# Six stages from the int8 feed-forward to the second softmax attention, put in one block without barriers

**Profiler page.** One profiled execution on the slowest core, in us unless ns is written; L12 is line 12 of the kernel. 1 busy time (PEld: TensorE's weight loads), 2 busy tenths in 40 slices (PEclk: granted clock), 3 DMA queues, 4 the chain that ended last, 5 costly groups with the idle time before them and its releaser, 6 DMA issues.

```text
span 3282.1 us, 78570 instructions
## 1 busy us (share of the span) xinstructions
PE 2945.8 (90%) x24633; PEld 2215.6 (68%) x24646; DVE 2780.9 (85%) x9101; ACT 2342.4 (71%) x7540; POOL 2319.9 (71%) x3111
## 2 busy tenths in 40 slices
PE   6639998289667999599999999999999999999998
PEld 5526775167435777477777777777777777777776
DVE  4369997599898998698898989898999889898987
ACT  3275665878796666477777777777777777777776
POOL 1179997565687666377777777777777777777777
PEclk7559998589678999799999999999999999999999
DMA  3000000022000110300000000000000000000000
GB/s 107 19 10 17 16 17 8 17 74 72 5 1 17 29 31 28 114 21 8 7 9 9 7 8 8 9 8 8 7 9 9 8 7 9 9 8 8 8 8 5
DMA packets 133086, 63.73 MB, mean 19 GB/s; under 512 B 20544, under 2 KB 132288, under 8 KB 132672
## 3 DMA queue, kind: packets, MB, share of 16 engines
q1 hardware_dynamic: 132672, 58.70, 6.3%
HBM read 41.82 MB, written 8.45 MB: 15 GB/s over the span
## 4 chain that ended last, share of the span: by engine, by line
PE 57%; ACT 1%; DVE 1%; POOL 0%; DMA 0%; issue 0%; SPq 0%; POOLq 0%; ACTq 0%; DVEq 0%
PE ps_sw_a L2173 23%; PE ps_sw_d L2173 21%; PE ps_sw_w L2219 4%; PE ps_sw_w L2206 3%; PE ps_sw_s L2188 2%; PE ps_sw_s L2230 2%; PE ps_sw_m L2195 1%; ACT sw_scaled L1914 0%; PE ps_sw_m L2181 0%; DVE sw_v_part L2069 0%; DMA sw_v<-in_L_ffn_v_w 0%; ACT sw_probs L1963 0%; DVE sw_v_low L2008 0%; ACT sw_v_high L1969 0%; PE ps_sw_w L2236 0%
## 5 line engine op out<-in xcount | busy, mean ns | idle before, releaser
L1914 ACT ACTIVATE sw_scaled<-ps_sw_a,sw_gate_o 128x128 f32<-128x128 f32 x2048 | 620.3, 447 | 254.1 <-PE ps_sw_a L2173 248.2
L1914 ACT ACTIVATE sw_scaled<-ps_sw_a,sw_gate_v 128x128 f32<-128x128 f32 x2048 | 597.4, 448 | 194.4 <-PE ps_sw_a L2173 192.7
L2069 DVE SCALAR_TENSOR_TENSOR sw_o_part<-ps_sw_d,sw_gate_o,sw_o_part 128x128 f32<-128x128 f32 x1920 | 554.9, 338 | 63.2 <-PE ps_sw_d L2173 60.5
L1841 POOL TENSOR_TENSOR sw_v_pair<-sw_v_part,sw_scaled 128x256 f32<-128x256 f32 x512 | 382.1, 746 | 156.0 <-DVE sw_v_part L2069 98.9
L2069 DVE SCALAR_TENSOR_TENSOR sw_v_part<-ps_sw_d,sw_gate_v,sw_scaled 128x128 f32<-128x128 f32 x1024 | 303.7, 337 | 122.1 <-PE ps_sw_d L2173 104.7
L1867 POOL TENSOR_TENSOR sw_o_rest<-sw_o_rest,sw_scaled 128x256 f32<-128x256 f32 x384 | 285.4, 743 | 157.9 <-ACT sw_scaled L1914 120.8
L2069 DVE SCALAR_TENSOR_TENSOR sw_v_part<-ps_sw_d,sw_gate_v,sw_v_part 128x128 f32<-128x128 f32 x1024 | 304.1, 337 | 0.0
L1870 POOL TENSOR_TENSOR sw_o_rest<-sw_o_rest,sw_scaled 128x256 f32<-128x256 f32 x384 | 282.6, 736 | 30.1
L1846 POOL TENSOR_TENSOR sw_v<-sw_v_pair 128x128 f32<-128x128 f32 x512 | 243.8, 476 | 40.1
L985 POOL TENSOR_TENSOR at_key_wide<-at_keyT,c_half_heads 128x1024 f32<-128x1024 f32 x128 | 242.6, 1895 | 4.2 <-ACT at_keyT L1082 4.2
L2173 PE MATMUL ps_sw_a<-sw_v_high,sw_xT_high 128*128 128x512 f32 x512 | 234.6, 458 | 8.2 <-DVE sw_v_low L2008 8.2
(11 more groups left out here) (337 smaller groups left out, 8584.4 us busy)
## 6 DMA issues: line engine op xcount, KB each, us to landing
at_ctxT<-ctx_T SPq DMA_DIRECT2D x128, 64.0 KB, 1.8
re_values<-in_ctx SPq DMA_DIRECT2D x128, 64.0 KB, 2.4
x<-in_x SPq DMA_DIRECT2D x16, 256.0 KB, 3.4
l_ctx<-in_ctx SPq DMA_DIRECT2D x16, 256.0 KB, 3.0
re_ctx<-in_ctx SPq DMA_DIRECT2D x16, 256.0 KB, 3.2
scratch_x<-x SPq DMA_DIRECT2D x64, 64.0 KB, 1.9
sw_x<-scratch_x SPq DMA_DIRECT2D x64, 64.0 KB, 1.9
sw_x_res<-scratch_x SPq DMA_DIRECT2D x64, 64.0 KB, 1.8
```

Of the source, the lines that this page charges most:

```text
L1841: pool.tensor_tensor(v_pair[:, h % 2], v_part[:, h], scaled[:, h % 4, 2:4], ALU.add)\
L1914: act.activation(scaled[:, h % 4, e], ps_a[h % 2][:, e], ACT.Copy, scale=gates[:, s, h, HALF_E + e:HALF_E + e + 1]).then_inc(a_scaled[kind ...
L2069: dve.scalar_tensor_tensor(out=acc[:, e % 2], in0=ps_d[h % 2][:, e], scalar=gates[:, s, h, e:e + 1], in1=before, op0=ALU.mult, op1=ALU.add ...
```

**Old kernel.**

- time, median of 3 runs: 3280.29 us
- the profiled execution's own time: 3283.84 us
- its span in the trace: 3282.1 us
- busy: PE, DVE, ACT, POOL: 2945.8, 2780.9, 2342.4, 2319.9 us
- mean granted clock of TensorE: 0.923 of full speed

**Task.**

```python
# x, context: 128 sequences x 64 tokens x 128 features, float32; 16 heads of 8, except the last stage
x = x + gate * lag_attention(x, ctx)              # top lags of a correlation
x = x + gate * int8_matmul(layernorm(x), rhs)     # ff0: rows quantised to int8, 128 -> 128
x = x + gate * softmax_attention(layernorm(x), ctx)   # at1: causal, padding mask
x = x + gate * int8_matmul(layernorm(x), weight)      # ff1: the same, with ternary weights
x = x + gate * retention(layernorm(x), ctx)           # re: rotated q and k, scores * decay, no softmax
x = x + gate * bitlinear_swiglu(layernorm(x))         # gf: 128 -> 512 -> 128, rows quantised, silu
x = x + gate * softmax_attention(layernorm(x), ctx)   # at3: no causal mask
x = x + gate * switch_head_attention(x, ctx)          # 8 heads of 128, 8 experts, top 2
```

**Change tried.** The six stage functions no longer open a block of their own. Each returns a Part: for every engine its list of steps. A new function, `chain`, merges the six lists of an engine by a fixed start and pace (slots of the first stage as the unit) and issues them in one block. Waits on the predecessor's semaphores stand in for the barriers: `x` for the data of a tile, `buffers` for SBUF that is laid over that of an earlier stage, and a name for each PSUM bank. All else in the stage functions is re-indented, with these differences: the attentions read the transposed context in place, without the copy; ff0 has 2 instead of 4 buffers of `rows`, gf 3 instead of 4 of `hT`; the order of the PSUM banks is set; the ACT tables are loaded at fixed steps; retention's warming matmuls write another bank; the waits for constants sit at the first use.

```diff
+class Part:
+    def __init__(self, q, count, bufs, **engines):
+        self.q, self.count, self.bufs, self.engines = q, count, bufs, engines
+    def begins(self, start, pace):
+        self.start, self.pace = start, pace
+        return self
+
+def chained(parts, engine, eng):
+    stages = [part.engines[engine](eng) if engine in part.engines else [] for part in parts]
+    slots = [(part.start + t / part.pace, n, t) for n, part in enumerate(parts) if stages[n]
+             for t in range(part.count + max(lag for lag, _ in stages[n]))]
+    for _, n, t in sorted(slots):
+        for lag, step in stages[n]:
+            i = t - lag
+            if 0 <= i < parts[n].count:
+                step(i, i % parts[n].bufs, i // parts[n].bufs)
...
+    @contextmanager
+    def laid_over(self, sbuf=True):
+        outer, outer_banks = self.stack, self.banks
+        with ExitStack() as held:
+            self.stack, self.banks = (held, held) if sbuf else (outer, held)
+            try:
+                yield
+            finally:
+                self.stack, self.banks = outer, outer_banks
...
+            else:
+                if g == 0:
+                    dve.wait_ge(*after["buffers"])
+                dve.wait_ge(after["x"], N * g + N)
+            for n in range(N):
+                dve.bn_stats(stats[:, s, n], tile(g, n)).then_inc(q["stats"], 1)
...
-                def fetch(i, s, r):
-                    if not first(i, NS):
-                        sp.wait_ge(q["proj"], i - NS + 1)
-                    sp.dma_start(ctxT[:, s], tile_of(CT, i)).then_inc(ctx_in[s], 16)
...
-                    pe.wait_ge(ctx_in[s], 16 * r + 16)
-                    pe.matmul(ps_qk[:, 1], W["k"][:], ctxT[:, s], start=True, stop=True)
+            pe.matmul(ps_qk[:, 1], W["k"][:], CT[:, i], start=True, stop=True)
...
+def chain(k, A, C, W, X, CT, OUT0, x3):
+    nc = k.nc
+    waits = {n: {} for n in ("at1", "ff1", "re", "gf", "at3")}
+    with k.laid_over():
+        at1 = softmax_attention(k, A, C, W, X, CT, 1, waits["at1"])
+    with k.laid_over():
+        at3 = softmax_attention(k, A, C, W, X, CT, 3, waits["at3"], x3)
+    with k.laid_over(sbuf=False):
+        re = retention(k, A, C, X, waits["re"])
+    with k.laid_over():
+        ff0 = feed_forward_int(k, A, C, W, X, 0, OUT0, {})
+    with k.laid_over():
+        ff1 = feed_forward_int(k, A, C, W, X, 1, None, waits["ff1"])
+    with k.laid_over(sbuf=False):
+        gf = feed_forward_gated(k, A, C, W, X, waits["gf"])
+    G, T = GROUPS, TILES
+    waits["at1"].update(x=lambda i: (ff0.q["x"], i // GROUP + 1), a=(ff0.q["added"], G), qkv=(ff0.q["added"], G),
+                        scores=(ff0.q["qT"], G), turned=(ff0.q["y"], T), o=(ff0.q["y"], T))
+    waits["ff1"].update(buffers=(ff0.q["x"], G), x=at1.q["x"], turned=(at1.q["masked"], T), product=(at1.q["p_kept"], T))
+    waits["re"].update(buffers=(at1.q["x"], T), x=ff1.q["x"], s1=(ff1.q["qT"], G), o=(ff1.q["y"], T))
+    waits["gf"].update(buffers=(ff1.q["x"], G), x=re.q["x"], turn_x=(re.q["kT"], G), down=(re.q["x"], T),
+                       gate_up={0: [(re.q["wide"], HEADS // 2 * G), (re.q["probs"], T - 1)], 1: [(re.q["probs"], T)]},
+                       turn_h={0: [(re.q["probs"], T)], 1: [(re.q["x"], T - 1)]})
+    waits["at3"].update(buffers=(re.q["x"], T), x=lambda i: (gf.q["x"], i + 1), a=(gf.q["xT"], G),
+                        qkv=(gf.q["hidden"], T), scores=(gf.q["hidden"], T), turned=(gf.q["hT"], T), o=(gf.q["x"], T))
+    parts = [ff0.begins(0, 1), at1.begins(16, 1), ff1.begins(82, 1), re.begins(95, 2), gf.begins(129, 2), at3.begins(165.5, 2)]
+    with nc.Block() as block:
...
+        @block.tensor
+        def _(pe):
+            chained(parts, "tensor", pe)
...
             prepare_weights(k, A, W)
+            OUT0 = k.sb("out0", [P, 2, TILES, 4])
             with k.scope():
                 V0 = k.sb("v0", [P, TILES, C0])
-                OUT0 = k.sb("out0", [P, 2, TILES, 4])
                 GT = load_and_correlate(k, A, C, X, CT, V0)
                 lag_weights(k, A, C, GT, OUT0, V0, scratch)
-                feed_forward_int(k, A, C, W, X, 0, OUT0)
-            softmax_attention(k, A, C, W, X, CT, 1)
-            feed_forward_int(k, A, C, W, X, 1, None)
-            retention(k, A, C, X)
-            feed_forward_gated(k, A, C, W, X)
-            softmax_attention(k, A, C, W, X, CT, 3, x3)
+            with k.scope():
+                chain(k, A, C, W, X, CT, OUT0, x3)
```

More of the change, by code:

```diff
@@ L709, with feed_forward_int @@
 GROUP_BUFS = 4
[L712 to L724, removed]
+def feed_forward_int(k, A, C, W, X, layer, OUT0, after):
     w16 = W["ff0"] if layer == 0 else W["ff1"]
@@ L900, in softmax_attention @@
-def softmax_attention(k, A, C, W, X, CT, layer, out=None):
-    nc = k.nc
+    name = f"ff{layer}"
+    stats = k.sb(name + "_stats", [P, NB, N, 6])
+    mv = k.sb(name + "_mv", [P, NB, N, 2])
+    small = {n: k.sb(f"{name}_{n}", [P, NB, N]) for n in ("var", "rstd", "nmr", "amax", "scale", "inv", "out_scale")}
+    xhat = k.sb(name + "_xhat", [P, NB, N, P])
+    shifted = k.sb(name + "_shifted", [P, NB, N, P])
+    q16 = k.sb(name + "_q16", [P, NB, N, P], BF16)
+    qT = k.sb(name + "_qT", [P, NB, N, P], BF16)
@@ new lines, in feed_forward_int @@
+    y = k.sb(name + "_y", [P, NB, N, P])
+    rows = k.sb(name + "_rows", [P, 2, N, P]) if layer == 0 else None
+    ps_rows = [k.psum(f"{name}_rows{n}", [P, N, P]) for n in range(2)]
+    ps_q = [k.psum(f"{name}_q{n}", [P, N, P], BF16) for n in range(2)]
+    ps_y = [k.psum(f"{name}_y{n}", [P, N, P]) for n in range(2)]
+    q = k.sems(name, "stats", "moments", "var_eps", "rstd", "nmr", "xhat", "absmax", "scale", "inverse", "shifted", "rounded",
+               "turned", "qT", "product", "y", "x", "spread rows added weighed" if layer == 0 else "out_scale")
@@ new lines, in feed_forward_int, with gpsimd, rstd, add @@
+    y_scale = small["scale"] if layer == 0 else small["out_scale"]
+    def gpsimd(pool):
+        def rstd(g, s, r):
+            pool.wait_ge(q["var_eps"], g + 1)
+            if g >= NB:
+                pool.wait_ge(q["xhat"], N * (g - NB + 1))
+            pool.tensor_tensor(small["rstd"][:, s], small["var"][:, s], C["minus_half"][:].broadcast_to([P, N]),
+                               ALU.pow).then_inc(q["rstd"], 1)
+        def add(g, s, r):
+            pool.wait_ge(q["y"], N * g + N)
+            if layer == 0:
+                pool.tensor_tensor(y[:, s], y[:, s], W["ff0_scale"][:].unsqueeze(1).broadcast_to([P, N, P]),
+                                   ALU.mult).then_inc(q["weighed"], 1)
+                pool.wait_ge(q["weighed"], g + 1)
+            pool.tensor_tensor(group(g), group(g), y[:, s], ALU.add).then_inc(q["x"], 1)
+        def spread(g, s, r):
+            if g >= 2:
+                pool.wait_ge(q["rows"], g - 1)
+            for h in range(2):
+                pool.tensor_copy(rows[:, g % 2].rearrange("p n (h m r) -> p h n m r", h=2, r=4)[:, h],
+                                 OUT0[:, h, g * N:(g + 1) * N].unsqueeze(2).broadcast_to([P, N, S // 4, 4]))\
+                    .then_inc(q["spread"], 1)
+        return ([(0, spread)] if layer == 0 else []) + [(6, add), (1, rstd)]
@@ new lines, in scalar, with begin, output, normalise @@
+    def scalar(act):
+        def begin():
+            act.preload_act_table(ACT.Exp)
+        def output(g, s, r):
+            act.wait_ge(q["product"], g + 1)
+            if layer == 1:
+                act.wait_ge(q["out_scale"], g + 1)
+            if g >= NB:
+                act.wait_ge(q["x"], g - NB + 1)
+            for n in range(N):
+                act.activation(y[:, s, n], ps_y[g % 2][:, n], ACT.Copy, scale=y_scale[:, s, n:n + 1])\
+                    .then_inc(q["y"], 1)
+        def normalise(g, s, r):
+            act.wait_ge(q["nmr"], g + 1)
+            for n in range(N):
+                act.activation(xhat[:, s, n], tile(g, n), ACT.Identity, bias=small["nmr"][:, s, n:n + 1],
+                               scale=small["rstd"][:, s, n:n + 1]).then_inc(q["xhat"], 1)
+        def keep(g, s, r):
+            act.wait_ge(q["turned"], g + 1)
+            if g >= NB:
+                act.wait_ge(q["product"], g - NB + 1)
+            act.activation(qT[:, s], ps_q[g % 2], ACT.Copy).then_inc(q["qT"], 1)
+        def shift(g, s, r):
+            act.wait_ge(q["inverse"], g + 1)
+            if g >= NB:
+                act.wait_ge(q["rounded"], g - NB + 1)
+            for n in range(N):
+                act.activation(shifted[:, s, n], xhat[:, s, n], ACT.Copy, bias=ROUND,
+                               scale=small["inv"][:, s, n:n + 1]).then_inc(q["shifted"], 1)
+        return [(0, once(begin)), (6, output), (2, normalise), (5, keep), (3, shift)]
@@ new lines, in tensor, with turn_rows, turned, product @@
+    def tensor(pe):
+        def turn_rows(g, s, r):
+            pe.wait_ge(q["spread"], 2 * g + 2)
+            if g >= 2:
+                pe.wait_ge(q["added"], g - 1)
```

(276 more changed lines are left out.)

1252 lines of the change are left out of this document (470 added, 782 removed).

**Forecast.** The prediction took engine work as fixed and waiting at the five seams as what can go: 64 us, plus 15 us, less 9 us, a gain of 70 us (2.1%) to 3210 us, with a range of 3178 to 3242 us.

**After the run.** The edit saved 1.6% of the run time.

The kernel takes 3229.14 us (median of 4 runs, 3223.22 to 3234.49) against 3282.01 us before (4 runs, 3280.03 to 3284.41). The ratio is 0.984, with a 95% interval of 0.9825 to 0.9856: 1.6% faster, some 53 us. The profiled execution took 3223.22 us, its span is 3221.4 us, and the mean granted clock rose from 0.923 to 0.935.

What follows compares the result with a forecast made beforehand.

Steps and rivals of the forecast that it cites:

- only waiting goes and no work: At the five seams: tail of one stage runs in the head of the next; no arithmetic goes away, only waiting does.
- a drain and a fill: At the five seams: a stage drains, all engines meet at a barrier, the next fills its pipeline from nothing.
- the stretch less the time of its busiest engine: Cautious bound per seam: 11.9, 14.0, 17.3, 11.0 and 10.1 us saved, 64 us in sum, all on the path.
- the prediction's rival: At each seam an engine's queue waits behind the other stage; five stalls of 15 us give 3291 us; chance of slower 0.03.
- the middle of every stage as untouched: Stage middles are not short of work (PE 240.00, POOL 239.53 of 240 us in the first attention); overlap cannot shorten them.
- The added 15 us: At the seams: 15 us more gain, for PE time at the lower clock and three seams whose busiest engine limits neither neighbour.
- The 9 us taken off: In the in-order queues: slots of different length mix and a late bank or buffer holds an engine; 9 us less gain.
- the copies of the context count for nothing: Attentions: removed copies of the transposed context are a small DMA share (0.05 from 300 to 540 us), hidden; nothing counted.
- should keep its time: The last stage, from about 1335 us on, was forecast to take as long as before.

**Why the prediction was right in its direction and its range, and where its sum was off.**

The prediction was 3210 us, a gain of 70 us within a range of 3178 to 3242; the kernel takes 3229.14 us and gained some 53. A seam is the stretch around the end of one stage and the start of the next; the chain runs from ff0's first operation to at3's last write of X.

- **Main cause of the outcome: the head of a stage now runs in the tail of its predecessor.** With all six stages in one block but nothing interleaved, the chain takes 1160.7 us; interleaved it takes 1125.1; in the kernel before, 1179.2. So interleaving gives 35.6 us and the single block 18.5. That only waiting goes and no work was right: busy time is the same within 12 us on every engine, and the slots in the middle of both softmax attentions are 4.68 and 4.66 us before and after.
- **The single block helps mostly through earlier loads, which the prediction did not name.** At each barrier it saw a drain and a fill; in two of them a wait for loads was hidden: 7.46 us for the padding mask at at1's start, and 5.05 us, in the run that held the loads, for retention's first context tiles. With these loads held until the stage before had ended, in one block and without interleaving, 13.6 us of the 18.5 came back in the two stretches concerned, and 9.9 us in the chain as a whole (a stretch of one trace is good to about 2 us). What else the single block brings, the missing barriers among it, is worth 5 to 9 us over five seams.
- **The step that failed: "the stretch less the time of its busiest engine" as a cautious bound for what a seam gives back.** It gave 64.3 us for five seams; 54.1 were saved. It held at ff0 to at1 (12.9 saved, 11.9 forecast) and re to gf (12.9, 11.0), the first in part by luck, as 9.5 of its 12.9 us came with the single block alone and only 3.5 by interleaving; it was 2 us too high at gf to at3 (8.0, 10.1) and failed at both seams of ff1: 8.1 for 14.0 and 11.8 for 17.3 us. A seam gets as short as its busiest engine's time only if that engine never waits. In the changed kernel VectorE, the busiest, works 25.05 of the 35 us around at1's end and 29.95 of the 40 us around ff1's. That steps of two stages queue behind one another there, as the prediction's rival had it, is likely but was not isolated.
- **About half of the 10 us that were missing lie in ff1's own slot.** The prediction took the middle of every stage as untouched. ff1 came out of the seam in another phase: GpSimd's add of 1.26 us starts just ahead of a small VectorE operation, which then takes 0.98 instead of 0.17 us, and the slot grew from 4.20 to 4.55 us. Making the add wait until that operation is done brought back 4.20 us and took 5.2 us off the chain. The rest, about 5 us, stays open. One thing seen there: retention's two sine products on VectorE take 2.89 us together in this seam, 1.82 us at retention's start in the old trace and 0.84 us further on; that GpSimd's work beside them is the reason was not tried.
- The Trainium skill, "SBUF — State Buffer", section "Who interferes with whom", says that VectorE's second port pair is GpSimd's only pair and that, where a VectorE operation needs it too, the engine which comes first holds it for its whole instruction. The trace agrees: the held scale ended at 565.98 us, the add at 565.95. By the same section a VectorE operation that does not need the pair is not held, and that agrees too: in the old trace a reciprocal that began 0.28 us into such an add took 0.16 us.
- **The added 15 us for PE time at the lower clock and for seams whose busiest engine limits neither neighbour: no run shows them.** The granted clock of the five seams was 0.50 to 0.72 and is 0.52 to 1.00, and PE's busy time fell by 11.6 us over the whole kernel, but the chain saved less than the first term alone. The 9 us taken off for slots of different length and late buffers came near the shortfall, 64.3 - 54.1 = 10.2, in part by luck: half of that is ff1's new phase, which the prediction had not named. Without the 15 us (64 - 9 = 55 us) the forecast would have been 3225 us.
- **That the copies of the context count for nothing was right**: the new stage functions in six blocks, which read it in place, take 3285.25 us, ratio 1.0005 (0.9995 to 1.0015).
- **The last stage "should keep its time": off by 3 us.** From the last x of at3 to the end it takes 1955.0 instead of 1952.1 us, and 1953.9 to 1956.6 in the five other kernels with the new functions. The reason stays open.
- **The rival, stalls at every seam that eat the gain (3291 us), did not come**: each seam is shorter. At ff1, where such stalls may be part of it, the two seams fell 11 us short of the forecast, not 75. Even there interleaving pays: with retention begun only after ff1's last slot and all else interleaved, the stretch from the middle of ff1 to the middle of retention went back from 135.8 to 147.6 us and the kernel took 3243.44 us. By the kernel with one block and no interleaving (141.7 us) it is 5.9 us and not 11.8; in the execution with the later start TensorE's granted clock was low for 10 us more of retention (0.53 against 1.00).

**What to carry to other kernels.**

Before joining stages, look at what ends the first wait behind each barrier: where it is a DMA of constants, an early load takes that part of the gain without any interleaving (10 to 14 of 54.1 us here). Look also at when that load was issued: the idle time in the brackets can be the predecessor's tail for the most part (about 3 of 10.80 us were the load). Take "stretch less busiest engine" as what is gained if that engine never waits; at the two seams of the stage that lives on a tight loop between VectorE and GpSimd it was 58 and 68% of that (8.1 of 14.0, 11.8 of 17.3 us). After the change compare the slot of each stage where it runs alone: a stage can leave a seam in another phase and pay in every slot (0.35 us of 4.20 here).

**What the runs showed of the hardware.**

A VectorE operation on 128 x 4 floats took 0.17 us alone and 0.98 us when a GpSimd add of 1.26 us on 128 x 512 floats had begun 0.31 us before it, while four moments operations (0.86 us together) and a reciprocal (0.16 us) beside such adds kept their time. Here the phase decided whether the operation that is held lies on the slot's loop: in the old trace the same add held an output scale (0.66 us) instead, and the slot was 0.35 us shorter.

The start of ff0, behind the loading of x and the lag attention, lies at 149.3 to 150.8 us in five of the seven profiled executions and at 141.3 and 141.6 in two. Runs of the kernel before lie 9.0 us apart (3279.21 to 3288.19), those of the changed one 11.3 us. That the loading is the reason for the spread of the times was not tried.
